# Unused gaps between the operand arrays of TensorE in an attention block

### What does this kernel compute?

```python
xn = group_norm(x, gn_gamma, gn_beta)              # 32 groups, (16, 512, 1024)
q, k, v = conv1x1(xn, wq, bq), conv1x1(xn, wk, bk), conv1x1(xn, wv, bv)
energy = jnp.einsum('bci,bcj->bij', q, k) * C ** (-0.5)
attn = jax.nn.softmax(energy, axis=-1)
out = jnp.einsum('bij,bcj->bci', attn, v)
return conv1x1(out, wp, bp) + x
```

### What does the change do?

Unused arrays are allocated ahead of some operand arrays and shift the start of everything behind them. No instruction is added, and none is moved. All operand slices of the matmuls begin at multiples of 512 bytes from the start of their array, and each big array is a multiple of 512 bytes long. So before the change u, g, m and xn all have the same address modulo 512; v and pt share another one, because the small arrays between m and v don't add up to a multiple of 512.

```diff
         x_in = sb("x_in", [P, 2, N])
         xn_hi = [sb(f"xn_hi{p}", [P, KC, N], F32R) for p in range(2)]
         xn_lo = [sb(f"xn_lo{p}", [P, KC, N], F32R) for p in range(2)]
+        sb("gap_u_hi", [P, 24])
         u_hi = sb("u_hi", [P, KC, HN], F32R)
+        sb("gap_u_lo", [P, 8])
         u_lo = sb("u_lo", [P, KC, HN], F32R)
         prob = sb("prob", [P, N])
         blocks_out = sb("blocks_out", [P, NQ, NT, Q])
         blocks_in = sb("blocks_in", [P, NQ, NT, Q])
+        sb("gap_g_hi", [P, 104])
         g_hi = sb("g_hi", [P, KC, C], F32R)
+        sb("gap_g_lo", [P, 8])
         g_lo = sb("g_lo", [P, KC, C], F32R)
+        sb("gap_m_hi", [P, 32])
         m_hi = sb("m_hi", [P, KC, C], F32R)
+        sb("gap_m_lo", [P, 32])
         m_lo = sb("m_lo", [P, KC, C], F32R)
         res = sb("res", [P, 2, HN])
         kdot = sb("kdot", [P, N])
@@ -159,7 +165,9 @@
             x_0 = early.enter_context(nc.sbuf_tensor("x_0", [P, KC, N], F32))
             bias_dot = early.enter_context(nc.sbuf_tensor("bias_dot", [P, 3, C], F32))
         v_hi = sb("v_hi", [P, NT, C], F32R)
+        sb("gap_v_lo", [P, 8])
         v_lo = sb("v_lo", [P, NT, C], F32R)
+        sb("gap_pt", [P, 64])
         pt_hi = sb("pt_hi", [P, NT, HN], F32R)
         pt_lo = sb("pt_lo", [P, NT, HN], F32R)
```

### Where does the old version spend its time?

The page is one execution under the profiler, slowest core; times in us unless marked ns, Lnnn a source line. Parts: engine busy times, 40 slices in busy tenths (PEclk is TensorE's granted clock), DMA queues, the critical chain, the costliest instruction groups (busy, mean ns, idle before and its releaser), DMA issues.

```text
span 2143.8 us, 25779 instructions
## 1 busy us (share of the span) xinstructions
PE 2138.1 (100%) x9386; PEld 1756.0 (82%) x9386; DVE 1255.9 (59%) x1992; ACT 522.1 (24%) x713; POOL 32.9 (2%) x82
## 2 busy tenths in 40 slices
PE   9999999999999999999999999999999999999999
PEld 5888888888888888888888888888888888888887
DVE  8664665646656466564656646466464665646443
ACT  2322222222222122222222222222222222222221
POOL 1000000000000000000000000000000000000000
PEclk9999999999999999999999999999999999999999
DMA  4343342433424244242432424334243342423314
GB/s 147 97 130 108 96 136 85 138 99 116 129 80 137 95 133 138 65 137 94 133 123 80 132 93 135 111 93 133 87 131 109 95 137 84 138 98 118 112 56 137
DMA packets 140717, 240.87 MB, mean 112 GB/s; under 512 B 15664, under 2 KB 81200, under 8 KB 140592
## 3 DMA queue, kind: packets, MB, share of 16 engines
q1 hardware_dynamic: 139200, 236.00, 35.2%
q10 hardware_dynamic: 1392, 3.15, 0.4%
HBM read 138.42 MB, written 100.66 MB: 112 GB/s over the span
## 4 chain that ended last, share of the span: by engine, by line
PE 100%; DVE 0%; POOL 0%; issue 0%; DVEq 0%; POOLq 0%
PE ps_e L446 33%; PE ps_a L387 22%; PE ps_a L388 22%; PE ps_a L389 22%; PE ps_a L503 1%; PE ps_a L515 1%; PE ps_e L497 0%; PE ps_e L425 0%; PE ps_a L430 0%; DVE res L791 0%; POOL kdot L339 0%; DVE t_bias L742 0%; PE ps_e L424 0%; POOL eps L340 0%; DVEq L739 0%
## 5 line engine op out<-in xcount | busy, mean ns | idle before, releaser
L389 PE MATMUL ps_a<-pt_hi,v_lo 128*128 128x512 f32 x992 | 386.6, 390 | 0.0
L388 PE MATMUL ps_a<-pt_lo,v_hi 128*128 128x512 f32 x992 | 386.5, 390 | 0.0
L387 PE MATMUL ps_a<-pt_hi,v_hi 128*128 128x512 f32 x992 | 385.9, 389 | 0.0
L446 PE MATMUL ps_e<-xn_hi,u_hi 128*128 128x512 f32 x1024 | 319.0, 393 | 0.8 <-DVE t_bias L742 0.8
L446 PE MATMUL ps_e<-xn_hi,u_lo 128*128 128x512 f32 x1024 | 315.7, 389 | 0.0
L446 PE MATMUL ps_e<-xn_lo,u_hi 128*128 128x512 f32 x1024 | 315.6, 389 | 0.0
L567 ACT ACTIVATE pt_hi<-blocks_in 128x1024 fp32r<-128x1024 f32 x124 | 131.4, 1060 | 638.2 <-PE ps_a L389 415.7
L760 DVE TENSOR_REDUCE row_max<-ps_e 128x1 f32<-128x1024 f32 x128 | 156.5, 1223 | 197.7 <-PE ps_e L446 195.9
L791 DVE SCALAR_TENSOR_TENSOR res<-ps_a,o_bias,res 128x512 f32<-128x512 f32 x128 | 95.6, 748 | 240.8 <-PE ps_a L389 232.9
L562 ACT ACTIVATE prob<-ps_e,neg_shift 128x1024 f32<-128x1024 f32 x128 | 142.3, 1111 | 377.8 <-DVE neg_shift L762 377.7
L446 PEld LDWEIGHTS ps_e<-xn_lo,u_hi 128*128 128x128 f32 x1024 | 192.2, 188 | 40.7
(11 more groups left out here) (99 smaller groups left out, 2174.5 us busy)
## 6 DMA issues: line engine op xcount, KB each, us to landing
scratch<-blocks_out SPq DMA_DIRECT2D x512, 128.0 KB, 2.3
blocks_in<-scratch SPq DMA_DIRECT2D x128, 512.0 KB, 3.4
res<-x SPq DMA_DIRECT2D x128, 256.0 KB, 3.4
out<-res SPq DMA_DIRECT2D x128, 256.0 KB, 2.0
x_in<-x SPq DMA_DIRECT2D x60, 512.0 KB, 5.2
w_k<-wk ACTq DMA_DIRECT2D x4, 256.0 KB, 5.1
w_q<-wq SPq DMA_DIRECT2D x4, 256.0 KB, 5.8
x<-x ACTq DMA_DIRECT2D x2, 512.0 KB, 10.4
```

The costliest lines, as they stand in the source:

```text
L387: nc.tensor.matmul(acc, left_hi(k), right_hi(k), start=(k == 0), stop=False)
L388: nc.tensor.matmul(acc, left_hi(k), right_lo(k), start=False, stop=False)
L389: last = nc.tensor.matmul(acc, left_lo(k), right_hi(k), start=False, stop=(k == n - 1))
L446: last = nc.tensor.matmul(ps_e[:, t % 2, pix], left[:, k, tile], right[:, k, pix], start=start, stop=stop)
```

### What were the times without the change?

| what | value |
|---|---|
| median time of two runs | 2145.56 us |
| span of the profiled execution | 2143.8 us |
| TensorE matmul (PE) busy | 2138.1 us, 9386 instructions |
| weight load (PEld) busy | 1756.0 us, 9386 instructions |
| VectorE (DVE) busy | 1255.9 us |
| ScalarE (ACT) busy | 522.1 us |
| PE in the chain that ended last | 100% |
| HBM traffic over the span | 112 GB/s |
| granted TensorE clock, 100 to 2140 us | 1.00 |

### Did it help?

Slower: a run takes 2.1% more time than it did.

The kernel with the gaps took 2191.91 us (2191.87 to 2191.96, two runs) against 2145.56 us before. The ratio is 1.0212, with a 95% interval of 1.0183 to 1.0242. So the kernel is slower, clear of the noise; that it is slower by over 2% isn't settled.

A forecast was written before the change was run, and what follows sets the result against it. TensorE's matmuls were taken to bound the kernel: 9216 products at 226.7 ns make 2089 us, plus 55 us for the start and small matmuls. Less 51 us of expected gain, the forecast was 2095 us, range 2035 to 2195 us.

The forecast's parts named there:

- the last 96 products: End of the last image, xn moving and v stationary: 233.7 ns each, so pace seems to depend on relative address.
- neither the best nor the worst: Stationary and moving arrays at equal addresses: claimed to be just one case of the two streams meeting in memory.
- the 13.4 ns over 213.3 ns: Extra time of each 512-column product over full clock, read as load meeting moving stream; at most 123 us removable.
- 5.5 ns on average: Expected gain per product from the new nonzero relations, 51 us in all.
- The only row that spoke of another relation: Timeline at the last image's end, xn moving, v stationary: 27 products at 233.7 ns each, against 226.7 in mid-run.
- the strongest way to the other side: Zero is the good relation, any other costs 7 ns a product: 65 us more, 2210 us; slower by over 2%, 0.26.
- likeliest case: Whole kernel at 2095 us, new relations taking away 51 us; chance of faster by over 2%, 0.44.

### Why was the prediction wrong?

The main cause: the pace of TensorE's products depends on the relation of their two operands, which is the address of the stationary slice less that of the moving one, modulo 256 bytes. The kernel before had all but its last 96 products at the best relation, zero, and the gaps moved nearly all of them to others. Measured in one run with everything else equal, a product of 128 stationary and 512 moving columns starts 226.7 ns after the one before at a relation of 256, 512, 768 or 1024 bytes, and 229.5 to 234 ns after it at every other multiple of 32 bytes. In the kernel that is 4 to 6 ns on 9120 products, 46 us.

- The prediction said that TensorE bounds the kernel from end to end and that the time is the number of products times their pace. That held. The starts of the matmuls account for the whole slowdown: 15.8 us in the scores, 18.3 in the output products, 6.3 in U and 5.9 in V. With the gaps of u alone the kernel took 2162.93 us, 17.8 us more than before; the scores paid 17.0 us of it, and no other stage changed by more than 0.9. Only the pace before was read a little low: 226.7 ns comes from 30 output products, and the mean of all products of 512 columns was 227.9 ns, so they made up 2100 us and not 2089.
- It said that the relative address matters, from the last 96 products, which stood at 160 bytes and took 233.7 ns. That held too, within half a nanosecond: measured by itself, a relation of 160 bytes takes 233.3 ns. With all arrays shifted alike by 96 bytes the kernel took 2145.51 us, so it isn't the address by itself.
- It took equal addresses as "neither the best nor the worst" relation, and the 13.4 ns over 213.3 ns as something that other relations would take away, 5.5 ns on average. This is the step that failed. No relation of 36 measured ran steadily below 226.7 ns, and the change added 5.0 ns a product in place of taking 5.5 away. The only row that spoke of another relation said slower, and the prediction left that reading to the strongest way to the other side and put its likeliest case, 2095 us, on a gain that no row showed. The measured time lies inside the stated range of 2035 to 2195 us, but close to its upper end and for the opposite reason, so that is no merit of the likeliest case.
- The strongest way to the other side, 2210 us if zero is the good relation, had the mechanism and was high by 18 us: it set 7 ns on each product, and the change cost 5.0 ns on average (46.3 us / 9216), from 227.9 to 232.9. The products of U and V paid only 4 ns, U from 229.0 to 233.1 and V from 227.4 to 231.2; the output products paid 6.2 ns.
- It counted on some pairs gaining most of the 13.4 ns and on all new relations being other than zero. No stage gained. v_lo stands at 256 bytes to pt, which is as good as zero, and kept nothing of it, since v_hi stands at 224 bytes against pt (512 less 288): with loads in turns of 224, 224 and 256 bytes the pace is 233.3 ns. With gaps of 256 bytes only, so that every pair but that of the last 96 products stands at 0 or 256, the kernel took 2145.23 us.
- It read the 13.4 ns as the load and the moving stream meeting in the memory. That is not shown. With a quarter of the columns to load, a product of 512 moving columns still took 230 to 232 ns, so the extra isn't read turns in proportion to the load. And at relation zero it is 13.3 to 13.4 ns with 512, 384 and 256 moving columns alike, a cost paid once a product.

On this point the Trainium skill says, in TensorE: Matmul & The Clock Gate, section "Step-by-step: what each phase is for", that TensorE reads the moving operand and the stationary one through two independent ports and that loading the next slice takes no read bandwidth from the running matmul. Read as saying that the place of the next slice can't slow the running product, it isn't borne out here: with the own pair at zero and the next slice 96 or 160 bytes off the moving slice in work, the product went from 227 to 234 ns. The measurement decides. What inside the memory or the engine is behind it stays open, and so does why the opposite case, the own pair 96 bytes apart and the next slice at zero, still took 230.2 ns.

### What carries over to other kernels?

Where TensorE runs full products of 128 stationary and 512 moving columns in float32r back to back, keep the stationary and the moving arrays at the same address modulo 256 bytes, the high and the low part alike, and keep small arrays with odd sizes from coming between them. It is worth about 3% of the pace (226.7 against 233 to 234 ns) and costs no time. Other operand types were not measured, and other shapes had another order, so it is checked by the distance between two matmuls' starts in the timeline, not by busy time. When one row of the trace shows how the machine answers to a change, let it set the likeliest case, and ask for a row of its own before a gain is counted.

### What did the runs show of the hardware that was not expected?

- The period is 256 bytes, and the penalty hardly grows with the distance: 4 bytes off costs 5.8 ns (232.5 ns), 8 bytes 4.4 and 128 bytes 6.9. Only 192 bytes modulo 256 is clearly cheaper, at 229.6 ns.
- The good pace can take some products to set in. At relation zero, right behind the kernel's own work, the first distances are 237, 227, 233 and 232 ns, then 226 to 228, and with both arrays shifted alike it takes seven products; yet at 256, 512, 768 and 1024 bytes it is there from the first. What decides this wasn't tested. Off the good relation the distances go round in a fixed pattern, for 96 bytes 231, 234, 235, 233, 232, 237, 238, and again.
- The rule depends on the shape. With 64 stationary columns a relation of 96 bytes took 227.8 ns and zero 230.0; with 384 moving columns both took 173.4 to 173.8 ns; with 256, 96 bytes took 117.3 ns and zero 120.0. No narrower load brought a product of 512 moving columns below the pace of a full load at relation zero.
- Even at its best a product of 512 columns took 226.7 ns at a granted clock of 1.00 (2.4 GHz), 13.4 ns over its columns, and with 384 and 256 columns it was 13.3 ns over them. The Trainium skill, in TensorE: Matmul & The Clock Gate, section "Back-to-back issue gap", gives 518 cycles for 512 columns as the gap of a single matmul without the budget of a weight load, an estimate of 215.8 ns at 2.4 GHz; no steady pace here, with a load for each product, came near it.
